# GCN's weights after its gathers, and the order of the sums in the GAT passes of a four-layer graph network

### Which function is being tuned?

```python
h = relu(layernorm(x));  x = x + GAT(GAT(h))    # 4 heads: softmax over a node's edges, twice
h = relu(layernorm(x));  x = x + GCN(h)
h = relu(layernorm(x));  x = x + GATv2(h)       # 4 heads, edge features, graph norm
h = relu(layernorm(x));  x = x + Attention(h)   # 8 heads
# GCN, with norm = deg ** -0.5:
hw = h @ W
msg = norm[src] * hw[src] * edge_weight
out = relu(segment_sum(msg, dst) * norm + b)
```

### Which lines change?

- The sources' factor `norm` is multiplied into the layer norm's scale, so that ScalarE writes `norm * relu(layernorm(x))` straight to the rows of GCN's table. The transposes, the product with `W_G`, its copies and its scaling between GAT2 and GCN go. `W_G` is applied to the finished sums, in the matmul that turns them back.
- In the GAT passes steps 2 and 3 of the sums of the group before are moved from before the scores to between the links of the chain, on TensorE and VectorE alike, as the other two softmax passes have them.
- In the other transitions the transposes, their copies and the product follow the residual one batch sooner.

```diff
                         i0, i1 = batch(b)[0], batch(b)[-1] + 1
-                        sp.wait_ge(tab_made.sem, tab_made.at(q, parts_of(q, b)[-1] + 1))
+                        if q == GCN:
+                            sp.wait_ge(hn_made.sem, hn_made.at(q, b + 1))
+                        else:
+                            sp.wait_ge(tab_made.sem, tab_made.at(q, parts_of(q, b)[-1] + 1))
                         if q == ATTN:
...
                                 aggregate(before, 1)
-                        early = q in (GAT1, GAT2)
-                        if before is not None and early:
-                            aggregate(before, 2)
-                            aggregate(before, 3)
                         turn_scores(gr)
                         turn_ends(gr)
-                        if before is not None and not early:
+                        if before is not None:
                             aggregate(before, 2)
                         turn_carry(gr)
-                        if before is not None and not early:
+                        if before is not None:
                             aggregate(before, 3)
...
                     for j, i in enumerate(batch(b)):
-                        last = tr(b_acc[b % 4][:, j * P:(j + 1) * P], node_columns(acc, i), ident)
+                        o = b_acc[b % 4][:, j * P:(j + 1) * P]
+                        if q == GCN:
+                            last = mm(o, node_columns(acc, i), wt(W_G), start=True, stop=True)
+                        else:
+                            last = tr(o, node_columns(acc, i), ident)
                     last.then_inc(acc_turned.sem, 1)
...
                 def to_next(q, nxt, residual):
-                    for b in range(NB + 6):
+                    for b in range(NB + 5):
                         if b < NB:
                             residual(q, b)
-                        if b >= 6:
-                            table(nxt, b - 6)
-                        if 5 <= b < NB + 5:
-                            turn_hidden(nxt, b - 5)
+                        if b >= 5:
+                            table(nxt, b - 5)
+                        if 4 <= b < NB + 4:
+                            turn_hidden(nxt, b - 4)
                     tables_done(nxt)
...
                 turn_node_sums(GAT2)
-                to_next(GAT2, GCN, turn_sums)
+                for b in range(NB):
+                    turn_sums(GAT2, b)
                 gcn_pass(GCN)
...
                 act.wait_ge(ln_made.sem, ln_made.at(q, b + 1))
-                if some(b + 1 - HN[q] // TB):
+                if q == GCN:
+                    act.wait_ge(loop_made.sem, loop_made.at(GAT2, b + 1))
+                elif some(b + 1 - HN[q] // TB):
                     act.wait_ge(hn_turned.sem, hn_turned.at(q, b + 1 - HN[q] // TB))
                 for i in batch(b):
-                    last = func(hn[:, i % HN[q], :], x[:, i, :], ACT.Relu, bias=lnv[:, 1, i:i + 1], scale=lnv[:, 0, i:i + 1])
+                    to = hrow[:, i, 0:D] if q == GCN else hn[:, i % HN[q], :]
+                    last = func(to, x[:, i, :], ACT.Relu, bias=lnv[:, 1, i:i + 1], scale=lnv[:, 0, i:i + 1])
                 last.then_inc(hn_made.sem, 1)
...
                         bank = b_table[t % 2]
-                        if q == GCN:
-                            for j in range(n):
-                                last = func(hrow[:, i0 + j, 0:D], bank[:, j * D:(j + 1) * D], ACT.Copy,
-                                            scale=norm[:, 1, i0 + j:i0 + j + 1])
-                        else:
-                            last = func(hrow[:, i0:i0 + n, :], by_row(bank[:, 0:n * HW], HW), ACT.Copy)
-                        last.then_inc(tab_made.sem, 1)
+                        func(hrow[:, i0:i0 + n, :], by_row(bank[:, 0:n * HW], HW), ACT.Copy).then_inc(tab_made.sem, 1)
...
                     if nxt == GCN:
                         func(norm[:, 1, :], norm[:, 0, :], ACT.Sqrt).then_inc(deg_root, 1)
                     deviation(nxt, 0)
-                    for b in range(NB + 4):
+                    for b in range(NB + 2):
                         if b + 1 < NB:
                             deviation(nxt, b + 1)
                         if b < NB:
                             normalize(nxt, b)
-                        if 3 <= b < NB + 3:
-                            hidden(nxt, b - 3)
-                        if b >= 4 and nxt == GCN:
-                            if b == 4:
-                                act.wait_ge(norm_made, 2)
-                            table(nxt, b - 4)
+                        if b >= 2 and nxt != GCN:
+                            hidden(nxt, b - 2)
                 for b in range(NB):
                     table(GAT1, b)
...
                 dve.wait_ge(ln_std.sem, ln_std.at(q, b + 1))
-                return step(v.reciprocal(lnv[:, 0, rows_of(b)], lnv[:, 2, rows_of(b)]))
+                scale = lnv[:, 0, rows_of(b)]
+                scaled_at = step(v.reciprocal(scale, lnv[:, 2, rows_of(b)]))
+                if q == GCN:
+                    dve.wait_ge(link_sem, scaled_at)
+                    scaled_at = step(v.tensor_tensor(scale, scale, norm[:, 1, rows_of(b)], ALU.mult))
+                return scaled_at
...
                             messages(before, 1)
                         row_pens(gr)
                         starts = windows(before) if before is not None else None
-                        early = q in (GAT1, GAT2)
-                        if before is not None and early:
-                            finish_before(before, starts)
                         if q in (GAT1, GAT2):
                             scores(gr)
                         elif q == GATV2:
...
                                     edge_scores(gr, t, "times")
                                 if t > 0:
                                     edge_scores(gr, t - 1, "sum")
-                        if before is not None and not early:
+                        if before is not None:
                             accumulate(before, 0, starts)
                         carry(gr)
-                        if before is not None and not early:
+                        if before is not None:
                             messages(before, 2)
                             accumulate(before, 1, starts)
                         rows(gr)
-                        if before is not None and not early:
+                        if before is not None:
                             messages(before, 3)
                             accumulate(before, 2, starts)
                         weigh(gr)
-                        if before is not None and not early:
+                        if before is not None:
                             accumulate(before, 3, starts)
                     def tail(gr):
...
                             row_shift(b - 2, row_scale(nxt, b - 2))
-                        if b >= 6 and nxt != GCN:
-                            table(nxt, b - 6)
+                        if b >= 5 and nxt != GCN:
+                            table(nxt, b - 5)
```

More of the change, by code:

```diff
@@ L84 @@
 PARTS = {q: -(-NI // n) for q, n in TPART.items()}
+TABLES = {q: n for q, n in PARTS.items() if q != GCN}
 STORES = {GAT1: PARTS[GAT1] + 2, GAT2: PARTS[GAT2] + 2, GCN: NB, GATV2: 2 * NB, ATTN: 2 * NB}
 SPLIT = 12
-HN = {GAT1: 8, GCN: 24, GATV2: 24, ATTN: 24}
+HN = {GAT1: 8, GATV2: 24, ATTN: 24}
 STEPS = {GATV2: {"add": (1, 3, 7, 11), "leaky": (2, 5, 9, 13), "times": (4, 8, 12, 15), "sum": (6, 10, 14, 16)},
@@ L320, in build @@
         hn_made = signal("normalized", {q: NB for q in LN_OF})
[L321 to L324, removed]
+        hn_turned = signal("normalized_transposed", {q: NB for q in (GAT1, GATV2, ATTN)})
+        ht_made = signal("hT_written", {q: NB for q in ALL if q != GCN})
+        tab_mm = signal("table_product", TABLES)
+        tab_made = signal("table_rows", TABLES)
         win_split = signal("window_parts_made", {GAT1: 2, GAT2: 2})
@@ L687, in table @@
                 def table(q, b):
-                    rhs = {GAT1: gat_w[:, 0, :], GAT2: gat_w[:, 1, :], GCN: wt(W_G),
+                    rhs = {GAT1: gat_w[:, 0, :], GAT2: gat_w[:, 1, :],
                            GATV2: wts[:, W_L:W_R + 1, :].rearrange("p n f -> p (n f)"),
@@ L1337, in clear @@
                     dve.wait_ge(cleared.sem, cleared.at(q, 2))
-                    if q in LN_OF:
+                    if q in (GATV2, ATTN):
                         dve.wait_ge(hn_turned.sem, hn_turned.at(q, NB))
@@ L1533, in weigh @@
                                 mend_made.sem, 1)
[L1535 to L1540, removed]
                     def body(gr, before):
```

### What did one profiled run look like?

How to read it: one execution, slowest core, us unless ns; L and a number is a source line. 1 busy time by engine, 2 the same in 40 slices (tenths; PEclk the granted TensorE clock), 3 DMA queues, 4 the chain that set the end, 5 groups by cost and what they waited for, 6 DMA issues and landing times.

```text
span 3429.8 us, 56744 instructions
## 1 busy us (share of the span) xinstructions
PE 2360.5 (69%) x16145; PEld 2030.4 (59%) x16145; DVE 1674.9 (49%) x5222; ACT 563.4 (16%) x1495; POOL 2079.0 (61%) x2136
## 2 busy tenths in 40 slices
PE   2776676647667666555555656776767488888888
PEld 2665565646556555555555545665655377777777
DVE  5344344433443444122222477778776556655654
ACT  3121121121111112100000111111211311111111
POOL 3766666367666664577777366666663465565561
PEclk7555555555555555555555667767776655555555
DMA  3222222122222220222222222222220232232231
GB/s 110 54 48 46 48 46 46 23 53 54 46 46 47 45 47 13 80 78 83 76 76 81 61 74 68 75 67 73 74 68 23 99 95 82 84 87 85 80 87 45
DMA packets 134119, 220.97 MB, mean 64 GB/s; under 512 B 54254, under 2 KB 80301, under 8 KB 133788
## 3 DMA queue, kind: packets, MB, share of 16 engines
q0 software_dynamic: 73216, 165.41, 18.9%
q1 hardware_dynamic: 60828, 54.72, 5.3%
HBM read 204.86 MB, written 15.10 MB: 64 GB/s over the span
## 4 chain that ended last, share of the span: by engine, by line
PE 47%; DVE 19%; issue 15%; POOL 10%; ACT 2%; DVEq 2%; DMA 2%; ACTq 0%; SPq 0%; POOLq 0%
PE bank L764 17%; POOL gathered_rows L585 10%; PE bank L768 7%; PE bank L714 5%; PE bank L751 4%; DVE scores L1437 3%; PE bank L746 3%; PE bank L742 2%; ACT one_hot_t L1060 2%; DVE edge_features L1425 2%; PE bank L697 2%; PE bank L857 2%; DMA gathered_rows<-gather_table,src_index 1%; DVE running_max L1464 1%; PE bank L778 1%
## 5 line engine op out<-in xcount | busy, mean ns | idle before, releaser
L585 POOL DMA_INDIRECT gathered_rows<-gather_table,src_index x2080 | 2003.1, 963 | 1077.0 <-issue 592.2
L764 PE MATMUL bank<-one_hot,messages 128*128 128x48 f32 x3328 | 760.0, 400 | 12.2 <-DVE acc L1400 4.7
L764 PEld LDWEIGHTS bank<-one_hot,messages 128*128 128x128 f32 x3328 | 700.8, 312 | 63.5 <-issue 28.4
L1400 DVE TENSOR_TENSOR acc<-acc,bank 128x48 f32 x416 | 84.2, 202 | 658.3 <-PE bank L768 647.8
L857 PE MATMUL bank<-one_hot,gathered_rows 128*128 128x48 f32 x832 | 201.4, 417 | 223.1 <-DMA gathered_rows<-gather_table,src_index 143.3
L857 PEld LDWEIGHTS bank<-one_hot,gathered_rows 128*128 128x128 f32 x832 | 185.2, 328 | 239.5 <-issue 194.9
L714 PE MATMUL bank<-identity,one_hot 128*48 128x128 bf16 x1664 | 238.8, 303 | 124.1 <-DVE one_hot L1351 61.6
L768 PE MATMUL bank<-one_hot,weights_and_max 128*9 128x48 f32 x3328 | 322.0, 268 | 0.0
L1380 DVE TENSOR_TENSOR messages<-gathered_rows,bank 128x512 f32<-128x512 f32 x416 | 271.9, 674 | 9.3 <-ACT weights_and_max L1074 3.8
L1060 ACT ACTIVATE one_hot_t<-bank 48x512 bf16<-48x512 bf16 (+1 forms) x364 | 213.9, 588 | 360.1 <-PE bank L714 357.9
L768 PEld LDWEIGHTS bank<-one_hot,weights_and_max 128*9 128x9 f32 x3328 | 232.5, 120 | 35.8
(11 more groups left out here) (196 smaller groups left out, 2839.4 us busy)
## 6 DMA issues: line engine op xcount, KB each, us to landing
gathered_rows<-gather_table,src_index POOLq DMA_INDIRECT x2080
edge_attr_ring<-in_edge_attr_dram SPq DMA_DIRECT2D x26, 512.0 KB
one_hot_t<-in_edge_attr_t_dram SPq DMA_DIRECT2D x52, 128.0 KB
edge_attr_ring<-in_edge_attr_t_dram SPq DMA_DIRECT2D x52, 128.0 KB, 2.7
window_rows<-window_table SPq DMA_DIRECT2D x208, 1.1 KB
window_rows<-window_table SPq DMA_DIRECT2D x104, 32.0 KB
gather_table<-node_rows SPq DMA_DIRECT2D x16, 198.0 KB, 3.1
gather_table<-node_rows SPq DMA_DIRECT2D x12, 256.0 KB, 2.3
```

The source lines that it names most:

```text
L585: g.indirect_dma_start(vring[:, par * GT + k, 0:ROWF[q]], None, gtab[q][:, :], bass.IndirectOffsetOnAxis(ap=idx_all[:, gr * GT + k:gr * GT ...
L764: mm(sums_of(path, u, j, ZR)[0], msg[:, u % 2, j, :], oh_wide[:, u % 2, j * P:j * P + W], start=j == 0 or path is WIDE, stop=j == QT - 1 o ...
```

### How fast was the old version?

| what | value |
|---|---|
| measured | 3429.78 us (3 runs) |
| the profiled execution: time, span | 3431.66 us, 3429.8 us |
| busy: PE, POOL, DVE, ACT | 69%, 61%, 49%, 16% of the span |
| chain that ended last: PE, DVE, issue, POOL | 47%, 19%, 15%, 10% |
| GCN's gathers, first to last landed | about 1397 to 1922 us |
| one step of sums in GAT2 (8 matmuls of 128 columns, 8 of 9) | 2.6 us |
| granted clock of TensorE in the GAT passes | about 0.5 |

### What was expected?

The chain between VectorE and TensorE was taken to bound the GAT passes, with GpSimd's gathers the limit after the change. Gains of 180 + 20 + 4 = 204 us gave 3226 us, between 3195 and 3275.

### What happened to the run time?

Change in run time: -4.8%.

The changed kernel takes 3265.84 us (3263.54 to 3267.41), the kernel before beside it 3430.07 us: a ratio of 0.9519, with a 95% interval of 0.9502 to 0.9535, 164 us less. Cut into stretches, the two traces show where that came from. A pass runs here from its first gather to the first transpose of its node sums (`zacc`); what lies between passes has its own lines. The last two columns belong to the first two experiments.

A forecast was written before the change was run, and what follows sets the result against it.

The forecast's parts named there:

- GCN's table: Between GAT2 and GCN: transposes, product and scaled copy go, last store near 1377 against 1395, about 20 us gained.
- the shorter lag: In the transitions other than GAT2 to GCN: starting one batch sooner gives perhaps 4 us.
- The main cause: GAT passes: moving two of four sum steps into TensorE's idle stretch cuts the chain to 18.6 us; gathers then limit.
- The size of a group's gain: GAT passes: each of some 25 groups a pass gets 3.5 us shorter, with GpSimd the limit at about 20 us.
- plus some 8 us in a pass because less work trails the last gather: End of each GAT pass: less work after the last gather saves some 8 us, added to the groups' gain.
- A sum that was too small by luck: The two GAT passes: group gains and pass ends together give about 90 us a pass, 180 us in all.
- The product in place of a transpose costs nothing: GCN pass: gathers stay the limit, so turning the sums by a product instead of a transpose costs nothing.
- The way to the other side: GAT passes: VectorE's additions between scans delay the chain, group 24.5 us instead of 23.5, time 3458 us; slower 0.03.

The follow-up runs named there:

- the first two experiments: New order of sums alone in the kernel before: 3277.34 us; changed kernel with the old lags between passes put back: 3259.69 us.

### Why was the prediction right, and where it was off by 40 us?

The forecast was 3226 us with a range of 3195 to 3275 us; 3265.84 us lies near its upper end. 204 us of gain were forecast and 164 us came, 166.7 us in the two profiled executions. Of what is missing there, 26 us lie in the GAT passes, 3 us at GCN's table, and 8 us in the shorter lag and GCN's product.

- **The main cause, right.** The prediction said that the chain between VectorE and TensorE paced a GAT group at 23.5 us, that moving two of the four steps of sums (matmuls that add a group's messages to their targets) into its gaps would bring the chain to about 18.6 us, and that 16 gathers on GpSimd would then hold the group near 20 us. With the order of the sums changed alone the kernel took 3277.3 us, 151.5 us less, and a GAT group 20.14 us instead of 23.35. With a quarter of GAT2's gathers left out of the changed kernel its group fell to 18.50 us; left out of the kernel before, it stayed at 23.35 us. The limit moved from the chain to the gathers.
- **The size of a group's gain, a little too large.** 3.5 us a group were taken from one pair of score sums 23.53 us apart and a floor of 20 us. The means are 23.35 and 20.13 us in GAT2, so it was 3.2 us there and 3.1 us in GAT1: 7 to 10 us less a pass.
- **The step that failed: "plus some 8 us in a pass because less work trails the last gather".** No such gain came on top of the groups'. The end of a pass did come closer to its last gather (37.7 us before, 24.1 us after in GAT2), but GpSimd no longer runs ahead of the chain there. From the last group's first scan to the transposes of the node sums the pass takes 18.6 us before and 20.2 us after, so the end costs 1.6 us instead of giving 8. Counted from the first scan to the end, GAT2 gives 25 x 3.22 - 1.6 = 79 us, which is what its trace shows (624.8 to 546.1 us); GAT1 gives 76 us.
- **A sum that was too small by luck.** 25 groups of 3.5 us and 8 us are 95.5 us a pass and 191 us for two, but the forecast took about 90 us and 180 us. 154 us came. The rounding hid 11 of the 37 us by which its own terms were too large.
- **GCN's table, nearly right.** 20 us were forecast for the shorter path from GAT2 to GCN, though the two times that it gave for the last store, 1395 and 1377 us, differ by 18 us; the stretch fell from 53.0 to 36.2 us. Normalizing starts 1.2 us later after the node sums than before, behind the added multiply of 0.99 us.
- **The shorter lag, wrong in sign.** It was to give perhaps 4 us, but the stretch between GCN and GATv2 grew from 51.7 to 57.1 us. TensorE takes its steps here in program order. One batch sooner, the first product of the next table stands ahead of the turn of the last batch of sums and waits for ScalarE; VectorE then waits 6.63 us for that turn. With the new lag and a plain transpose in GCN's turn the stretch took 54.0 us: 2.3 us are the lag's. Between GATv2 and attention the new lag gave at most 1.0 us: 77.8, 77.8 and 78.9 us in three kernels with it, 78.8 us in all with the old one.
- **"The product in place of a transpose costs nothing": wrong too.** The other 3.1 us are the product's (54.0 us with a transpose, 57.1 us with it, both at the new lag). At the old lag it costs 2.0 us: the first addition to `x` comes 5.27 us after the first turn of GCN's sums instead of 3.31 us. With the old lags in the changed kernel the stretch took 51.5 us, as if the product were free beside the 51.7 us before the change, but there TensorE's upper clock level came one batch sooner; a trace of the kernel before with the clock alike took 49.5 us.
- **The way to the other side did not come about.** VectorE's additions between the scans were feared to stretch a group to 24.5 us; the chain with them runs at 18.5 us where the gathers allow it.

The Trainium skill, page "Perfetto Trace Analysis", section "Identifying the Most-Contended Engine", says that the engine with the highest occupancy is the one to improve first, with TensorE's headroom judged by MFU, the share of its peak rate that its matmul work reaches, or by the busy share of its weight loads. By busy time and weight loads, that names GpSimd in GAT2 after the change (302.9 of 400 us, weight loads 275.9), and the trace agrees: with a quarter fewer gathers the group fell to 18.50 us. Before the change it names GpSimd too (268.6 of 400 us against 239.1), and there the measurement differs: a quarter fewer gathers left the group at 23.35 us. What fits here is the same page's section "Optimization Strategy", by which one looks at what ends the gaps on such an engine; the 3.8 us before a gather ended with VectorE's messages, which belong to the chain.

### What carries over to other kernels?

When two loops pace each other, work out the time that each would take alone; the gain from shortening one ends at the other (23.4 to 20.1 us here, not to 18.5). Take a pass's gain either from its groups or from its ends, not from both, and a group's length from the mean of many. On an engine that takes its steps in order, starting a later stage sooner can hold up the last steps of the earlier one: put them ahead of anything that may have to wait. A difference of a few us in one stretch is read from traces in which TensorE's clock is alike there; here the clock alone made 2.2 us of 51.7, about as much as each of the two causes that were sought (2.3 and 3.1 us).

### What was not expected of the hardware?

- A full GpSimd does not read as full. In the changed GAT2 pass it shows 302.9 busy us of 400, yet its 319 gathers, each 0.94 us and 0.30 us of issue, fill the stretch, and the pass takes the same 522 us for 416 gathers as GCN's does (522.0 and 522.7 us).
- The gathers' pace didn't suffer from busier neighbours: the median over the kernel stayed 944 ns, and GAT2's 416 gathers were busy 394.7 us before and 395.6 us after, while VectorE went from 159.8 to 184.9 busy us and TensorE's matmuls from 279.2 to 322.4 in the same 400 us.
- The same code can meet another clock in the same place. Between GCN and GATv2 the kernel before took 51.7 us with the products of GATv2's table for the second batch of nodes at a granted clock of 0.50 (3.78 us), and 49.5 us with them at 1.00 (1.99 us) in the run that only left out gathers of GAT2.
